# A transformer block on eight cores: the last head pair's maxima spread out, and two weight matrices loaded in eight pieces

**Profile.** One profiled execution on the slowest core, in us unless ns is written; L12 is line 12 of the kernel. 1 busy time (PEld: TensorE's weight loads), 2 busy tenths in 40 slices (PEclk: granted clock), 3 DMA queues, 4 the chain that ended last, 5 costly groups with the idle time before them and its releaser, 6 DMA issues.

```text
span 490.7 us, 7693 instructions; the slowest of 8 cores (478.1 to 490.7 us)
## 1 busy us (share of the span) xinstructions
PE 462.8 (94%) x2764; PEld 279.4 (57%) x2764; DVE 344.7 (70%) x533; ACT 226.6 (46%) x445; POOL 335.3 (68%) x273
## 2 busy tenths in 40 slices
PE   5997998899979999999999999999989998999997
PEld 4774554444534545454554545545544664989997
DVE  4778878788849788878878978888753125777442
ACT  1351654444343555536454464544544314656460
POOL 3255638589949989998998998998898929302100
PEclk8598999999989999999999999999999899999999
DMA  7500110001240120120012011011002100000001
GB/s 231 183 0 0 63 46 1 1 0 45 52 175 2 43 56 0 45 51 7 9 38 54 2 45 45 1 43 47 2 0 89 43 1 0 1 2 0 22 23 43
DMA packets 12453, 18.57 MB, mean 38 GB/s; under 512 B 5632, under 2 KB 9216, under 8 KB 11904
## 3 DMA queue, kind: packets, MB, share of 16 engines
q1 hardware_dynamic: 11568, 16.45, 10.9%
q10 hardware_dynamic: 848, 1.64, 1.0%
HBM read 12.66 MB, written 1.11 MB: 28 GB/s over the span
## 4 chain that ended last, share of the span: by engine, by line
PE 73%; DVE 10%; DMA 6%; issue 4%; ACT 3%; POOL 2%; ACTq 0%; DVEq 0%; POOLq 0%
PE O L765 18%; PE T L720 14%; PE M L530 8%; PE T L733 5%; DVE mxp L1191 5%; PE M L604 4%; PE R L484 4%; DMA mrows<-top 4%; PE T L604 4%; PE M L578 4%; DMA VS<-in_w_mod 3%; PE T L513 2%; POOL acc L1064 2%; PE T L545 1%; PE R L578 1%
## 5 line engine op out<-in xcount | busy, mean ns | idle before, releaser
L1064 POOL TENSOR_TENSOR acc<-acc,Pt 128x512 f32<-128x512 f32 x192 | 248.9, 1318 | 27.8 <-ACT Pt L917 17.1
L917 ACT ACTIVATE Pt<-T 128x512 f32<-128x512 f32 x256 | 135.7, 603 | 156.9 <-PE T L733 156.8
L1191 DVE TENSOR_REDUCE mxp<-M 128x2 f32<-128x1024 f32 x120 | 147.0, 1225 | 58.2 <-PE M L530 54.9
L765 PE MATMUL O<-Pt,Vp 128*64 128x512 f32 x512 | 125.7, 609 | 0.0
L530 PE MATMUL M<-k_high,q_high 64*128 64x512 f32 x251 | 59.7, 456 | 7.5 <-DVE mxp L1191 6.8
L765 PEld LDWEIGHTS O<-Pt,Vp 128*64 128x64 f32 x512 | 31.0, 137 | 61.5 <-issue 39.4
L530 PEld LDWEIGHTS M<-k_high,q_high 64*128 64x128 f32 x251 | 24.6, 184 | 66.0 <-DVE mxp L1191 33.9
L1064 POOL TENSOR_TENSOR acc<-Pt 128x512 f32<-128x512 f32 x32 | 41.5, 1319 | 24.4 <-ACT Pt L917 24.4
L733 PE MATMUL T<-mrows,spread 64*128 64x512 f32 x256 | 49.2, 400 | 4.4 <-DMA mrows<-top 4.3
L720 PE MATMUL T<-q_high,k_high 64*128 64x512 f32 x256 | 51.9, 401 | 0.2 <-ACT VS L805 0.2
L720 PE MATMUL T<-q_high,k_low 64*128 64x512 f32 x256 | 51.0, 394 | 0.0
(11 more groups left out here) (197 smaller groups left out, 695.7 us busy)
## 6 DMA issues: line engine op xcount, KB each, us to landing
Vp<-VS SPq DMA_DIRECT2D x8, 512.0 KB, 2.9
rb<-inverse_sums SPq DMA_DIRECT2D x14, 256.0 KB, 4.1
w_sb<-in_w SPq DMA_DIRECT2D x2, 1024.0 KB, 9.9
xt<-in_x SPq DMA_DIRECT2D x2, 512.0 KB, 5.6
VS<-in_w_mod ACTq DMA_DIRECT2D x1, 1024.0 KB, 12.7
wp<-in_w_pair SPq DMA_DIRECT2D x8, 128.0 KB, 3.9
cos_sin<-in_rope SPq DMA_DIRECT2D x1, 1024.0 KB, 14.5
wo<-in_w_out SPq DMA_DIRECT2D x1, 1024.0 KB, 4.9
```

The source lines that it names most:

```text
L765: mm = pe.matmul(OB[DH * h:DH * h + DH, :], Vp[u][:, k, DH * h:DH * h + DH], Pt[:, (2 * i + h) % P_RING, :], start=(k == 0), stop=(k == NT ...
L917: act.activation(Pt[:, j % P_RING, :], bank[:, :], ACT.Exp, scale=SCALE).then_inc(t_used, 1)
L1064: added = pool.tensor_tensor(sl, Pt[:, (j - 2 + h) % P_RING, :] if k == 1 else sl, Pt[:, (j + h) % P_RING, :], ALU.add)
L1191: dve.tensor_reduce(mxp[:, part, at:NT:TPH, m % 2], MM[:, :, :], AX.X, ALU.max).then_inc(m_used, 2)
```

**Old kernel.**

- time, median of 3 runs: 494.01 us (489.47 to 494.52)
- the profiled execution: 492.48 us
- its span, slowest core (core 4): 490.7 us (the others 478.1 to 489.5)
- TensorE (PE) busy: 462.8 us, 94%
- VectorE (DVE) busy: 344.7 us, 70%
- GpSimd (POOL) busy: 335.3 us, 68%
- ScalarE (ACT) busy: 226.6 us, 46%
- TensorE in 340 to 390 us (the last pair's larger part): 47.43 of 50 us
- DMA moved: 18.57 MB, mean 38 GB/s

**Reference program.**

```python
h = _layernorm(x) * (1 + ca) + sa
x = x + ga * attn(h)          # 16 heads of 64, S = 1024, D = 256, rotary q and k, softmax
h = _layernorm(x) * (1 + cb) + sb
x = x + gb * ffn(h)           # D -> 1024 -> D, exact GELU
# inside ffn: both weights get a low-rank addition made of a few tokens of the batch item
h1  = h @ (W1 + scale * m1).T + b1
out = gelu(h1) @ (W2 + scale * m2).T + b2
```

**Change tried.** The last pair's six remaining maxima move from slots 0, 1, 3, 4, 5, 7 to 1, 3, 5, 7, 9, 11; the transpose of its second rows moves from slot 10 to 13, its column sums from 19 to 21; the reciprocal of the pair before (`invert`) comes ahead of the last maxima on VectorE. W1 and W2 come in eight pieces of 256 KB, two in each of pairs 1 to 4, each behind an exponential of unit 9 or 11, in place of two loads of 1 MB in pair 1.

```diff
-OWN = maxima_items("max2", EARLY, (0, 1, 3, 4, 5, 7))
-LAST = sum(OWN[:5], []) + SUM + OWN[5] + \
-       [(None, "invert", 0), (10, "rows2", 1), (None, "normalise", 0), (19, "column", 0), (22, "inverse", 0),
-        (23, "out", 0), (None, "norm", 0), (31, "turn", 0), (None, "spread", 0)]
+LAST = A[0] + A[1] + A[2] + SUM + A[3] + A[4] + dve_item("invert") + A[5] + ROWS2 + \
+       [(None, "normalise", 0), (21, "column", 0), (22, "inverse", 0), (23, "out", 0),
+        (None, "norm", 0), (31, "turn", 0), (None, "spread", 0)]
...
+W_PIECES = {p: [(2 * p - 2, 9), (2 * p - 1, 11)] for p in range(1, 5)}
...
+            def load_w(n):
+
+                if n < 4:
+                    k, cols = n // 2, slice(n % 2 * HALF, (n % 2 + 1) * HALF)
+                    sp.dma_start(w1_sb[:, k, cols], w1[:, k, cols]).then_inc(w12_in, 16)
+                else:
+                    rows = slice(2 * (n - 4), 2 * (n - 3))
+                    sp.dma_start(w2_sb[:, rows, :], w2[:, rows, :]).then_inc(w12_in, 16)
...
-                if p == 1:
+                if p in W_PIECES:
                     sp.wait_ge(base_done, 2)
-                    sp.dma_start(w1_sb[:, :, :], w1).then_inc(w12_in, 16)
-                    sp.dma_start(w2_sb[:, :, :], w2).then_inc(w12_in, 16)
+                    for n, unit in W_PIECES[p]:
+                        sp.wait_ge(t_used, T_AT["score", p, 2 * unit] + 1)
+                        load_w(n)
...
-                dve.wait_ge(w12_in, 32)
+                dve.wait_ge(w12_in, 16 * 8)
```

**Forecast.** TensorE, busy 94% of the span, was taken to bound the kernel where the change acts. Terms 3.5 + 2.0 + 0.5 - 1.2 - 0.4 = 4.4 us less gave 489.6 us, range 485 to 493.5.

**Effect.** Faster: a run takes 1.2% less time than it did.

The changed kernel takes 487.65 us (median of 4 runs, 484.54 to 488.52) against 493.57 us for the kernel before in the same rounds (4 runs as well): a ratio of 0.988, 95% interval 0.9835 to 0.9926. It is faster by 5.9 us, about 1.2%. In some executions, whatever the kernel, the cores of one die (cores 0 to 3 or 4 to 7) show a lower granted clock and the time is longer: ratios and intervals leave such slow runs out, medians do not, and of a profile taken in one only the other die is read.

The account below looks back on a forecast made before the run.

Parts of the forecast that it names:

- the waits for the last pair's maxima: Last pair: maxima set a place apart, with P·V products between, no longer wait for VectorE; minus 2.0 us in four waits.
- its column sums: Last pair: the column sums lose their wait for GpSimd, 0.5 us.
- The 1.2 us: Last pair: new wait for the second rows, 3.4 us of work ahead against the 4.74 us rows take.
- the 0.4 us: Last pair: inverse rows directly follow the column sums and wait for the reciprocal; an estimated 0.4 us.
- the rival: Four pairs: eight pieces meet small transfers, costing TensorE 2 us each, plus last pair's rows wait; 499 us, no separate chance.
- the loads, 3.5 us taken off: Pair 1: with W1 and W2 in later pieces, TensorE's 3.84 us wait for second-half rows nearly goes; minus 3.5 us.
- lands behind them: Pair 1: the rows' small transfer lands behind the two 1 MB loads, so TensorE stood 3.84 us.
- the last pair, 0.9 us less in sum: Last pair: savings of 2.0 and 0.5 us against new waits of 1.2 and 0.4 us.

**Why the prediction was right, and where a step was off.**

The kernel takes the 16 heads as pairs 0 to 7. From each pair's scores TensorE takes off the row maxima; these "rows" reach it by a transpose and then a 4 KB transfer, once for each half of the queries. Products `P·V` are the matmuls with V, and the column sums are the softmax denominators.

**The main cause.** Two 1 MB loads of W1 and W2 went out in pair 1 within a microsecond of the 4 KB transfer of that pair's second maxima rows. On six of eight cores TensorE then waited 3.1 to 4.4 us for the rows and worked on at a lower clock; together 5.0 to 6.3 us. With the loads cut up and moved alone, the stretch from that pair's second rows to the next pair's first rows was 20.0 to 20.3 us on every core (before: 25.0 to 26.3 on those six) and the kernel took 490.52 us against 493.45. With the loads whole but let go behind the first use of the rows (and the last pair in its new order), it took 487.15 us, as the changed kernel (487.65). So the place of the loads is the cause, and moving them is enough. Their size matters too: eight pieces left at the old place, again with the new last pair, cost at most 2.4 us in that stretch, and the kernel took 489.05 us. The smaller part of the gain is the last pair's: with its new order alone the kernel took 491.19 us.

**Right: who waits for whom.** It was forecast that the rows would no longer be awaited in pair 1, that the waits for the last pair's maxima (2.0 us) and its column sums (0.5 us) would go, and that two new waits of 1.2 and 0.4 us would come, for the rows with too little work ahead of them and for the reciprocal. The old waits went (in pair 1 one core kept 0.62 us), and the new ones measured 1.16 and 0.39 us on the slowest core. The 1.2 us was worked out from the time that rows take; the 0.4 us was set beside a wait for another operation, VectorE's reduction of the maxima, so that it came out to 0.01 us is luck.

**Right: the pieces cost nothing that shows.** The forecast had the pieces start behind the landing of their pair's rows. On core 2 of the changed kernel pair 1's two pieces were issued from 140.03 us, behind the first use of the rows at 137.93. Against this stood the rival that pieces would meet small transfers in four pairs and cost 2 us in each. From pair 2's first rows to the last pair's first rows the cores took 200.2 to 202.2 us before and 200.2 to 202.0 after, 201.1 in the mean of both, so that cost is not there. The rival's 499 us was added up wrongly as well: four times 2 us on top of the forecast gives 497.6.

**Mis-sized: the loads, 3.5 us taken off.** From pair 1's second rows to pair 2's first rows the slowest core took 25.7 us before and 20.0 after, 5.7 less. The forecast priced the wait alone, and measured it is 3.84 us. Behind it TensorE ran 4.7 us at a granted clock of 0.53 and 0.70, and that cost most of the rest: the four matmuls of the rows, two for maxima and the P·V products took 4.4 us up to the start of the next matmul (138.35 to 142.71), against 2.7 us in the changed kernel (137.93 to 140.59), 1.7 us more. The matmul durations show it too (all instructions of one line in the kernel before, core 4: ns min, median, max):

```profile
L733 PE MATMUL T<-mrows,spread x256: 383/390/773, 67.3 to 406.1; 64*128 64x512 f32 x128
```

**Imprecise: "lands behind them".** The forecast had the rows' transfer land behind the loads. The rows landed 7.31 us after their issue, at 138.3 us; the first 1 MB load, issued at 130.69, took at least 9.0 us and was still on its way. The rows shared the DMA engines with the loads rather than queueing behind all of them. The chain of waits (kernel before, core 4: start, us, what) has the line, and the same line for an ordinary pair:

```profile
131.00 7.31 DMA mrows<-top
...
339.17 3.54 DMA mrows<-top
```

The Trainium skill, page "DMA: Bandwidth & Descriptors", section "Issuing engines are not separate DMA queues", says that transfers started by different engines run on the same 16 DMA engines and interleave. The trace agrees: ScalarE issued the rows and SyncE the loads.

**Mis-sized: the last pair, 0.9 us less in sum.** From the transpose of its first rows to the output projection it measured 1.6 us less (36.3 to 34.7) where the clock fell in both kernels. The listed waits give 2.5 - 1.55 = 0.95 us; for the rest there is an argument, not a test: a listed wait begins at the end of a matmul of 0.40 us, while the next would have started 0.23 us after its start, so each of the three waits saved is worth some 0.17 us more. On three cores (4, 5 and 6) it was 3.1 us or more; there the clock also stayed up behind the column sums, as it had not before.

**The sum.** On one core the parts add up to more than the 5.9 us by which the kernel got faster. The time is that of the slowest core, and the cores start unevenly. Core 4 before and core 2 after: up to the first transpose of rows 63.6 and 67.2 us (+3.6), pair 1 -5.7, last pair -1.6, and the pairs between -1.2 together give 490.7 - 4.9 = 485.8 us. The forecast of 489.6 us, with a range of 485 to 493.5, lay 2 us above the measured 487.65. It gave a gain of over 1% a chance of only 0.38, and that is where the time fell: both of its savings had been sized too small. That the total missed by less than the parts (4.4 us forecast, 5.9 measured, 7.3 from the parts on these two cores) is in part luck: the time of the slowest core holds its start as well, which the change does not touch and which was 3.6 us later in this profiled execution.

**What to carry to other kernels.**

Here a bulk load with much slack cost nothing by itself (TensorE was busy 9.00 of 9.00 us beside 2 MB); it cost 5.0 to 6.3 us when it was issued in the same moment as a small transfer that the bounding engine awaited. Look for the small transfers on the chain of waits and let the bulk go just behind their landing. Before cutting a load up, move it: cutting up in place left up to 2.4 us. When a wait of the bounding engine is priced, read the granted clock of the microseconds behind it as well.

**What was not expected of the hardware.**

Which transfer's issue ended first went with the loss. In the kernel before, cores 2 and 6 lost next to nothing in pair 1. On core 2 SyncE's issue of the first load took 1.05 us instead of 0.58 us and ended behind that of the rows; on core 6 the rows' issue ended ahead of it (timeline of all engines, core 2, core 4 for comparison below):

```profile
124.83 1.05 SPq L430 DMA_DIRECT2D w_sb<-in_w  x1
125.12 0.52 ACTq L848 DMA_DIRECT2D mrows<-top  x1
```

```profile
130.69 0.58 SPq L430 DMA_DIRECT2D w_sb<-in_w  x1
131.00 0.53 ACTq L848 DMA_DIRECT2D mrows<-top  x1
```

On core 4 the load's issue ended at 131.27, the rows' at 131.53, and the rows were late; on core 2 the order was the other way round (125.88 and 125.64), and the stretch from pair 1's second rows to pair 2's first rows took 20.4 us against 25.7. It is so on all eight cores: the load's issue ended first on the six that waited 3.1 to 4.4 us. With the new last pair alone, on cores 4 to 7, the rows' issue ended first on core 5 (wait 0.41 us) and the load's on cores 4, 6 and 7 (3.60, 2.22 and 3.47 us). No run set the order by itself.

The column sums (16 matmuls of one column in 1.9 us) are followed by a lower clock on some cores and not on others. In the changed kernel the windows behind them read, on core 2 and then on core 4 (stretch, its length, busy time and count of PE, PEld, DVE, ACT and POOL, granted clock, DMA share, GB/s):

```profile
384.00:388.40 4.40, 4.39 (x24) 2.15 (x24) 0.69 (x1) 0.00 (x0) 4.13 (x4) 0.61 0.01 2
```

```profile
382.60:385.40 2.80, 2.71 (x24) 1.44 (x24) 0.69 (x1) 0.00 (x0) 2.66 (x3) 1.00 0.01 3
```

The same 24 matmuls take 4.4 us on one and 2.8 us on the other. The clock stayed at 1.00 there on 3 of 16 cores with the old last pair (1 of 8 in the kernel before, 2 of 8 with the pieces alone) and on 12 of 24 with the new one (4 of 8 in the changed kernel, 3 with the whole loads let go later, 5 with the pieces at the old place). The new order seems to favour it; why is not shown.

The time up to the first transpose of rows, which the change does not touch, lay between 57.7 and 63.6 us over the cores of the kernel before and between 57.9 and 67.2 us in the changed one; the first product waited 7.4 us for the modulation weights on the slowest core after, 4.0 us before. Differences of a few microseconds are better read between marks inside each core than from spans.
